# A fused two-layer kernel: pathway gathers by way of DRAM, sorted rows one per slot, the pathway's product and sum on VectorE

## The diff under test

Gathers: GpSimd issues them in layer 0, one a slot in slots 3 to 6 of every 16, into two row buffers in turn; SyncE stores each to a DRAM array `pw_rows` in the order of the tokens, and later loads a block's 512 KB to `pw` with one plain DMA. A row buffer is gathered into again only when its store has landed. The pathway's product and sum are VectorE's, in the same slot as the one-hot compare. The sort has one scatter a slot over eight slots, except in the last block of each group, where two a slot over four slots stay. In a slot GpSimd issues the tile's result ahead of the sort. The zero fill of `sorted` is cut into 30 parts and spread over slots 8 to 15 of the first four blocks; SyncE's loop now begins at slot 0, and its remaining loads of `x`, the small parameters and `p2` are placed in it.

```diff
+GATHER, CLEAR, CLEARS = 3, 8, 15
+    pw_row = [at(J, 0, "pw_row0", [P, 2 * P]), at(O, 0, "pw_row1", [P, 2 * P])]
+    pw_rows = nc.dram_tensor("pw_rows", (NBATCH, P, 2 * P), F32, kind="Internal").ap()
...
VectorE
+        def pathway(b):
+            w.wait_ge(*norm_act.at(b, "n1z3"))
+            w.wait_ge(pw_loaded[b], 16)
+            if b > 0:
+                w.wait_ge(*feat_pe.at(b - 1, "t0"))
+            e.tensor_tensor(z2, z1, pw[:, :, 0:P], ALU.mult).then_inc(*pn_dve.up(b, "scaled"))
+            yield True
+            w.wait_ge(*pn_dve.at(b, "scaled"))
+            e.tensor_tensor(z2, z2, pw[:, :, P:2 * P], ALU.add).then_inc(*pn_dve.up(b, "shifted"))
+            yield True
...
-            finish(cond_due(g, F1, one_hot), cond_due(g, TAB, lambda b: table_scaled(b, 2)),
+            finish(cond_due(g, F1, one_hot), cond_due(g, PN, pathway), cond_due(g, TAB, lambda b: table_scaled(b, 2)),
...
GpSimd
-        def fetch(b, half):
...
-        def pathway(b):
...
+        def gather(c):
             w.wait_ge(loaded["tok"], 16)
+            if c >= 2:
+                w.wait_ge(pw_stored[c % 2], 16 * (c // 2))
+            e.indirect_dma_start(pw_row[c % 2], None, ins["pw"], bass.IndirectOffsetOnAxis(
+                ap=tok_ids[:, c:c + 1].bitcast(U32), axis=0)).then_inc(pw_gathered[c % 2], 16)
...
+        def sort_due(b, n):
+            if b % GROUP < GROUP - 1:
+                sort(b, n)
+            elif n < TILES:
+                sort(b, 2 * n)
+                sort(b, 2 * n + 1)
...
+            b, k = block_at(g, GATHER, TILES)
+            if b >= 0:
+                gather(TILES * b + k)
...
-            cond_due(g, PN, pathway)
-            cond_due(g, CHOOSE, rows)
-            for j in range(TILES):
-                cond_due(g, SORT + j, lambda b: sort(b, j))
-            for half in range(2):
-                if g - PN - 1 - half in COND_AT[:-1]:
-                    fetch(COND_AT.index(g - PN - 1 - half) + 1, half)
             t = tile_at(g, 4)
             if t >= 0:
                 spread_results(t)
+            cond_due(g, CHOOSE, rows)
+            for n in range(2 * TILES):
+                cond_due(g, SORT + n, lambda b: sort_due(b, n))
...
SyncE
+        def store_pathway(c):
+            w.wait_ge(pw_gathered[c % 2], 16 * (c // 2 + 1))
+            e.dma_start(pw_rows[c], pw_row[c % 2]).then_inc(pw_stored[c % 2], 16)
+
+        def load_pathway(b):
+            for k in range(2):
+                w.wait_ge(pw_stored[k], 16 * (TILES // 2) * (b + 1))
+            if b > 0:
+                w.wait_ge(*pn_dve.at(b - 1, "shifted"))
+            e.dma_start(pw, pw_rows[TILES * b:TILES * (b + 1)].rearrange("t p d -> p t d")).then_inc(pw_loaded[b], 16)
...
+        for g in range(END):
+            if g < TABLES and g % 16 == 0 and g // 16 + 4 < NBLK:
+                load_x(g // 16 + 4)
+            if g % 16 >= CLEAR and 8 * (g // 16) + g % 16 - CLEAR < 2 * CLEARS:
+                clear(8 * (g // 16) + g % 16 - CLEAR)
...
+            b, k = block_at(g, GATHER, TILES)
+            if b >= 0:
+                store_pathway(TILES * b + k)
+            if g == TABLES:
+                w.wait_ge(*outs_pe.at(NBLK - 1, "outs"))
+                load_pathway(0)
+                e.dma_start(p2, ins["p2"]).then_inc(loaded["p2"], 16)
...
+            if g - PN - 1 in COND_AT[:-1]:
+                load_pathway(COND_AT.index(g - PN - 1) + 1)
```

More of the change, by code:

```diff
@@ L356, in build @@
     ids_loaded = [semaphore(f"ids_loaded{k}") for k in range(2)]
+    pw_gathered = [semaphore(f"pw_gathered{k}") for k in range(2)]
+    pw_stored = [semaphore(f"pw_stored{k}") for k in range(2)]
     pw_loaded = [semaphore(f"pw_loaded{k}") for k in range(NBLK)]
@@ L410, in build @@
     norm_act = signal("norm_act", *numbered(("n1z", 4), ("n2z", 4)))
-    pn_pool = signal("pn_pool", "scaled", "shifted")
+    pn_dve = signal("pn_dve", "scaled", "shifted")
     feat_pe = signal("feat_pe", "t1", "t2", "tab2", "tab1", "t0", "tab0", "mixed", "h2")
@@ L1321, in norm_x @@
             yield from norm(norm_dve, b, "n1", x1[:, TILES * b:TILES * (b + 1), :], 0)
+        def pathway(b):
[8 more added lines that the diff above has]
+            yield True
         def norm_pn(b):
             w.wait_ge(*norm_act.at(b, "n1z3"))
-            w.wait_ge(*pn_pool.at(b, "shifted"))
+            w.wait_ge(*pn_dve.at(b, "shifted"))
             yield from norm(norm_dve, b, "n2", z2, 0)
@@ L1758, in normalised_x @@
             if b > 0:
-                w.wait_ge(*pn_pool.at(b - 1, "scaled"))
+                w.wait_ge(*pn_dve.at(b - 1, "scaled"))
                 w.wait_ge(*feat_pe.at(b - 1, "t1"))
@@ L1970, in rows, with sort @@
                 "p (t k) -> p t k", k=2)).then_inc(*rows_pool.up(b, "dest"))
-        def sort(b, j):
-            w.wait_ge(rows_zeroed[b // GROUP], 16)
+        def sort(b, n):
+            j, k = divmod(n, 2)
+            w.wait_ge(rows_zeroed[b // GROUP], 16 * CLEARS)
             w.wait_ge(*rows_pool.at(b, "dest"))
@@ L1977, in sort @@
             w.wait_ge(*weights_dve.at(b, "w1"))
-            for k in range(2):
-                e.indirect_dma_start(sorted_rows[b // GROUP], bass.IndirectOffsetOnAxis(
-                    ap=pos[b % 2][:, k, j:j + 1], axis=0), yx[b % 2][:, j, k, :], None).then_inc(rows_written[b], 16)
+            e.indirect_dma_start(sorted_rows[b // GROUP], bass.IndirectOffsetOnAxis(
+                ap=pos[b % 2][:, k, j:j + 1], axis=0), yx[b % 2][:, j, k, :], None).then_inc(rows_written[b], 16)
+        def sort_due(b, n):
[4 more added lines that the diff above has]
+                sort(b, 2 * n + 1)
         def spread_results(t):
@@ L2039, in load_ids, with clear @@
             e.dma_start(ids[b % 2], ins["ids"][:, b * BLK:(b + 1) * BLK]).then_inc(ids_loaded[b % 2], 16)
-        def clear(group):
+        def clear(part):
+            group, k = divmod(part, CLEARS)
             w.wait_ge(*zeroed.at(0, "row"))
             n = SORTED_ROWS // P
-            e.dma_start(sorted_rows[group].rearrange("(p n) d -> p n d", n=n),
-                        zero_row.unsqueeze(1).broadcast_to([P, n, ROW])).then_inc(rows_zeroed[group], 16)
+            m = n // CLEARS
+            e.dma_start(sorted_rows[group].rearrange("(p n) d -> p n d", n=n)[:, m * k:m * (k + 1), :],
+                        zero_row.unsqueeze(1).broadcast_to([P, m, ROW])).then_inc(rows_zeroed[group], 16)
         def load_experts(n):
@@ L2094, in _ @@
         e.dma_start(tok_ids, ins["tok_ids"]).then_inc(loaded["tok"], 16)
[L2095 to L2108, removed]
+        load_x(2)
+        load_x(3)
+        for g in range(END):
[3 more added lines that the diff above has]
+                clear(8 * (g // 16) + g % 16 - CLEAR)
+            if g == MLP - 10:
+                w.wait_ge(*keys_pe.at(NBLK - 1, "keys"))
+                e.dma_start(pm64, ins["pm64"]).then_inc(loaded["pm64"], 16)
+                e.dma_start(pm32, ins["pm32"]).then_inc(loaded["pm32"], 16)
+            b, k = block_at(g, GATHER, TILES)
[5 more added lines that the diff above has]
+                e.dma_start(p2, ins["p2"]).then_inc(loaded["p2"], 16)
+                load_ids(0)
+                load_ids(1)
+            if g - PN - 1 in COND_AT[:-1]:
+                load_pathway(COND_AT.index(g - PN - 1) + 1)
             if g == PARTS - 1:
```

4 lines of the change are left out of this document (removed).

## The computation

```python
n1 = layernorm(x)                                   # each token
pn = layernorm(n1 * pw_g[pathway_ids] + pw_b[pathway_ids])   # 125 x 128 tables, one row per token
...                                                 # five further features, a two-layer network -> y
logits = y @ router_w.T                             # 8 experts
top_w, top_i = top_k(softmax(logits), 2)            # two experts for each token
out = sum over the two of weight * expert(y)        # w_gate, w_up, silu, w_down
x = x + out
```

## The kernel as it stood

| | |
|---|---|
| runs | 910.65, 910.94, 914.58 us; median 910.94 |
| profiled execution | span 913.4 us from first to last instruction |
| busy | TensorE 78%, VectorE 69%, ScalarE 60%, GpSimd 59% |
| mean granted TensorE clock | 0.944 |

### Profiler output for the unedited kernel

The page is one execution under the profiler, slowest core; times in us unless marked ns, Lnnn a source line. Parts: engine busy times, 40 slices in busy tenths (PEclk is TensorE's granted clock), DMA queues, the critical chain, the costliest instruction groups (busy, mean ns, idle before and its releaser), DMA issues.

```text
span 913.4 us, 12673 instructions
## 1 busy us (share of the span) xinstructions
PE 716.5 (78%) x3283; PEld 527.4 (58%) x3283; DVE 630.4 (69%) x1800; ACT 543.8 (60%) x1555; POOL 534.4 (59%) x489
## 2 busy tenths in 40 slices
PE   2122988999999999997999898767675875769991
PEld 1021766777777778775776776545453543546561
DVE  4788877889888898898887876746862533412432
ACT  5423443687877777775676876577663533436661
POOL 4927597784957839567653638425626445455552
PEclk9999999999999999999999999978896878979996
DMA  7799669920000000000100001511122111115425
GB/s 219 220 144 144 68 94 145 149 32 1 13 1 0 1 1 6 1 1 0 58 13 23 24 13 47 176 39 41 55 56 65 36 48 52 48 59 154 121 77 155
DMA packets 72486, 59.35 MB, mean 65 GB/s; under 512 B 5728, under 2 KB 65280, under 8 KB 72288
## 3 DMA queue, kind: packets, MB, share of 16 engines
q1 hardware_dynamic: 66336, 44.97, 27.1%
q0 software_dynamic: 6080, 13.58, 4.4%
HBM read 29.08 MB, written 29.44 MB: 64 GB/s over the span
## 4 chain that ended last, share of the span: by engine, by line
PE 47%; DVE 22%; issue 9%; POOL 8%; ACT 6%; another core or an unknown queue 5%; DMA 1%; SPq 1%; POOLq 0%; DVEq 0%; ACTq 0%
PE bank L626 6%; PE bank L627 6%; PE bank L867 5%; PE bank L633 5%; PE bank L544 5%; POOL av_l L1922 4%; PE bank L887 3%; DVE z_l L1167 2%; PE bank L615 2%; ACT terms L1731 2%; PE bank L685 2%; PE bank L687 2%; PE bank L686 2%; DVE osum_l L1048 1%
## 5 line engine op out<-in xcount | busy, mean ns | idle before, releaser
L1928 POOL TENSOR_TENSOR zl_l<-z_l,zh_l 128x512 fp32r<-128x512 f32 x128 | 166.5, 1305 | 120.0 <-ACT zh_l L1681 119.8
L1731 ACT ACTIVATE terms<-bank,w_out_l 128x128 f32<-128x128 f32 x512 | 164.5, 501 | 82.6 <-PE bank L687 66.1
L1922 POOL TENSOR_TENSOR av_l<-sc_l,kd_l 128x512 f32<-128x512 f32 x124 | 150.8, 1248 | 36.6 <-ACT sc_l L1624 31.6
L626 PE MATMUL bank<-zh_l,wqkvhi_l 128*128 128x512 f32 x384 | 154.3, 402 | 2.3 <-ACT qT_l L1690 2.3
L627 PE MATMUL bank<-zh_l,wqkvlo_l 128*128 128x512 f32 x384 | 151.9, 396 | 0.0
L1985 POOL DMA_INDIRECT planes<-res_l,dest_l x78 | 76.3, 978 | 79.5 <-ACT res_l L1848 38.4
L633 PE MATMUL bank<-zl_l,wqkvhi_l 128*128 128x512 f32 x384 | 112.8, 402 | 4.2 <-POOL zl_l L1928 4.2
L1167 DVE TENSOR_TENSOR z_l<-x0T_l,bank 128x512 f32<-128x512 f32 x128 | 87.0, 680 | 34.0 <-PE bank L615 28.6
L1485 DVE TENSOR_TENSOR hp_l<-sg_l,bank 128x256 f32<-128x256 f32 x78 | 32.6, 419 | 105.5 <-ACT sg_l L1836 72.7
L1681 ACT ACTIVATE zh_l<-z_l 128x512 fp32r<-128x512 f32 x128 | 85.7, 669 | 25.4 <-PE bank L633 20.1
L1048 DVE TENSOR_REDUCE osum_l<-av_l 128x32 f32<-128x512 f32 x128 | 82.7, 677 | 11.9 <-POOL av_l L1922 11.6
(11 more groups left out here) (289 smaller groups left out, 1545.7 us busy)
## 6 DMA issues: line engine op xcount, KB each, us to landing
sorted<-zero_row SPq DMA_DIRECT2D x2, 8775.0 KB, 65.7
xs_l<-sorted SPq DMA_DIRECT2D x78, 65.0 KB
parts_l<-planes SPq DMA_DIRECT2D x16, 256.0 KB
w_ff_l<-in_w_ff SPq DMA_DIRECT2D x8, 384.0 KB, 3.9
xT_l<-in_xT SPq DMA_DIRECT2D x8, 256.0 KB, 4.1
x<-in_x_tok SPq DMA_DIRECT2D x1, 2048.0 KB, 9.9
ids_l<-in_ids SPq DMA_DIRECT2D x8, 256.0 KB
out<-x SPq DMA_DIRECT2D x8, 256.0 KB
```

Of the source, the lines that this page charges most:

```text
L626: e.matmul(bank[i], wqkv[0][:, k, i, :], zh[n % RING], start=k == 0, stop=False)
L1731: e.activation(terms[four // 2][:, :, n % 8], ob[:, col(i)], ACT.Copy, bias=0.0, scale=w_out[b % 2][:, j, n:n + 1]).then_inc(*out_act.up(b ...
L1922: e.tensor_tensor(dst, p, v, ALU.mult).then_inc(*av_made.up(av_count(b, n)[0], "av"))
L1928: e.tensor_tensor(zl[n % RING], z[n % 3], zh[n % RING].bitcast(F32), ALU.subtract).then_inc(*z_split.up(n, "z"))
```

## On the chip

The kernel now needs 4.6% less time.

The changed kernel takes 869.4 us (median of four runs, 864.7 to 874.5) against 910.8 us of the kernel before on the same chip: a ratio of 0.954, 95% interval 0.949 to 0.958. The forecast was 880 us with a range of 850 to 905; the time lies inside it, 10.6 us under the forecast. The profiled execution of the changed kernel is its longest run, 874.5 us, with a span of 872.6 us against 913.4.

The account below looks back on a forecast made before the run. GpSimd's back-to-back indirect DMAs were taken to hold up TensorE's signals in a chain across engines. Terms: 24 + 8.9 + 3 less, 3.2 + 1 more, so 31.7 us off the 913.4 us span, 881.7; forecast 880 us, range 850 to 905.

Parts of the forecast that it names:

- Rival 3: TensorE's late signals have another cause, such as its own instruction stream, and stay: 912 us, chance 0.07.
- Expert tiles: Tiles beside GpSimd's sorting of blocks 4 to 6 return to 3.56 us each: 24 us less, bounds 0 and 28.3.
- Rival 2: Two indirect DMAs a slot still fill GpSimd's queue; the tiles gain 10 us, not 24: 894 us, chance 0.12.
- Rival 1: All delays go, block 7's stretch too, and VectorE's relief pays for its work: 855 us, chance 0.15.
- Between layer 0 and the tiles: Four unknown-queue pieces, 16.4 us, become at most three, 7.5 us, beside runs of eight scatters: 8.9 us less.
- The pathway on VectorE: VectorE gets 11.0 us more work, charged 8.2; relief from GpSimd's instructions taken as 5: 3.2 us more.
- rival 5: VectorE inherits GpSimd's 45.1 us wait for `z1`, with the next tile's product queued behind: 930 us, chance 0.06.
- The end of layer 0: Splits no longer queue behind block 2's pathway, scatters and gathers on GpSimd: 3 us less (0 to 4.5).
- the gathers: 32 gather issues, 40.6 us of GpSimd, move into layer 0, mostly hidden by idle time: 1 us more (0 to 8).
- Rival 4: A row buffer's gather and store take longer than two slots, so layer 0's gathers are late: 909 us, chance 0.05.
- SyncE's queue: Zero-fill parts, 4.4 us each and 35 us for eight, land before the next block's first store: no cost.
- The signs: Right: unknown queue under 2%, products 3.5 to 4 us apart, splits await ScalarE. Wrong: late signals beside two a slot.

Follow-up runs that it names:

- experiment 6: The changed kernel with a pause after each of its 64 scatters, the results not paced: 874.8 us.
- experiment 9: Changed kernel with the pathway's product made three times on VectorE: 883.2 us; and with the pathway's product and sum left out: 872.9 us.
- Experiment 10: Changed kernel put back to two scatters a slot (882.5 us), each scatter writing 16 bytes of a row, not 520, into a narrow table: 974.6 us.

## Review

### Why the prediction was right, and where it was off

- **The cause** is shown: pauses alone take 31.4 us off the first 30 products of the kernel before, and the pauses in the changed kernel remove the rest beside the first group. Rival 3, another cause, is out. How such DMAs hold the signals up stays open.
- **Expert tiles, 24 us (0 to 28.3).** Measured 29.2 us (33.3 less, 4.1 given back), above its own upper bound: the term was mis-sized, for two reasons that partly cancel. The undisturbed pace was taken as 3.56 us a tile from stretches that were themselves disturbed; it is 3.0. Against that, "they can't run ahead" was wrong: a result and a scatter a slot do bunch once a slot is late, eight in a row at 730 us, and 7.0 us stay lost. Rival 2 had that mechanism and overrated it. That block 7's stretch stays was right, and it is now a limit: with 90.0 us for the first 30 products and not 97.0, tile 40 came only 4.1 us earlier, and the end not at all (experiment 6). Rival 1, for which that stretch had to fall away, is out.
- **Between layer 0 and the tiles, 8.9 us less, and the pathway, 3.2 more.** The way from the last split to tile 1 is 9.1 us shorter, all in all. The three pieces that were to stay, 7.5 us, are gone from the chain, so "eight in a row have cost each time" did not hold for the runs of eight scatters from 605.8 and from 635.8 us. Why they cost nothing no run tells. That 9.1 is near 8.9 is luck: all four pieces are gone, 16.4 us, and what took up the rest isn't known.
- **The pathway on VectorE.** The 3.2 us have the wrong sign as the price of the move: undone, it costs 16.0 us. The step saw GpSimd's 20.5 us of work and VectorE's 11.0, and left out that results and scatters stood behind GpSimd's wait for `z1` and then went in a run. The price on VectorE alone isn't known: experiment 9 has 13.8 us for 11.0 us added and no gain for 11.0 us taken away. The Trainium skill (SBUF — State Buffer, Who interferes with whom) has such an operation and a GpSimd instruction that reads SBUF exclude each other. Here all sixteen took 0.67 to 0.69 us, but this trace hardly tests the rule: only one of them had a split beside it, for its last 0.22 us (508.99 to 509.21). The work around it did meet splits: the one-hot compare just ahead of block 2's product, another kind of operation, took 1.56 us beside a split and 0.50 in block 3.
- **The wait for `z1`** cost VectorE 1.3 us once; rival 5 is out, as the earlier trace rows had suggested.
- **The end of layer 0, 3 us less, and the gathers, 1 more.** Together 2.3 us less, near the sum of 2, but within what tells nothing. So is the 1.3 us that layer 0 wins without gathers. The step's reason has no support: the last slots are as long as before, and with two scatters a slot layer 0 ended no later. Rival 4 is out: GpSimd stood 2.5 us in all before the 32 gathers, and never for a store.
- **SyncE's queue, nothing.** Right, and by its working: a single part of the zero fill took 15.4 us to land and not 4.4, but the parts overlapped, and the first eight had landed 32.7 us after the first was issued (forecast 35), before the next store. Experiment 10 shows what a slow fill would have done.
- **The signs.** Tile products 3.5 to 4 us apart: they came at 2.9 to 3.7. Under 2% for the unknown queue: 2.7%, missed, for the runs at 728 to 770 us. The last split waits for ScalarE (1.10 us) and not behind scatters, as forecast. But one sign of being wrong came too: late signals beside runs of two a slot, at 730 us.

No kernel of this study beat the changed one. What was not tried is block 7's scatters back to back with its results held back and paced behind them.

### What to carry to other kernels

When a reader of an engine's results stands and the trace calls the releaser remote, look at what other engines issue at that time: here GpSimd's indirect DMAs, and a pause of 0.6 us after each one was enough to test it, without moving anything. Don't leave an engine that issues such DMAs waiting for data of another stage with DMAs behind it: after the wait they go in a run. And before spending work on a stall, ask when the next stage's data are there: 7 us less beside the first group moved nothing, since the second group waited for its rows and the results held back went in a run of their own.

### What the runs showed of the hardware

- Delays read of TensorE's signals: 6.6 us beside eight indirect DMAs, 12.3 us beside seventeen at 1.26 us; none was in the chain where two came per 3.5 us. Runs of eight scatters before the tiles, from 605.8 and 635.8 us, had none in the chain either.
- In layer 0 of the kernel with narrow rows TensorE went on working while its signals were late: its next products began every 0.23 us, and ScalarE stood 6.4 us.
- An indirect DMA of 128 rows held GpSimd 0.96 us whether a row had 16 or 520 bytes, and rows of 16 bytes made the 30 tiles no faster (111.2 and 107.3 us).
- 272 KB written in pieces of 16 bytes took 68.9 us to land; 585 KB in pieces of 520 bytes took 15.4.
